# Written-out bodies, another order of small-tile steps and added identity products in a fused four-layer kernel

## The chip, the cores and the metric

The kernel runs on one core of a Trainium2 chip. The metric is device time in microseconds, from one launch that does the whole computation. TensorE (PE) multiplies and writes to PSUM, VectorE (DVE), ScalarE (ACT) and GpSimd (POOL) compute on the results, SyncE (SP) issues the DMAs. PSUM has eight banks here: `bank[0..3]` and the four of `quad`. They are called A0, A1, C0, C1, Q0, Q1, Q2, Q3.

## The reference

Four sublayers, each added to its input and normalized, on x of 8 batch elements x 512 rows x 128 columns (float32):

```python
x = _layernorm(x + _L0_attn_ref(x, Wq, Wk, Wv, Wc, Ltri))        # a: causal linear attention, 16 heads of 8
x = _layernorm(x + _L0_ffn_ref(x, w_gate, w_up, w_down))         # a: FP4-quantized gated FFN, 352 hidden
x = _layernorm(x + _L1_attn_ref(x, w_attn, w_proj))              # b: rotary softmax attention, window 64
x = _layernorm(x + _L1_ffn_ref(x, w1, w2, h1, h2, w3, scales))   # c, d: ternary FFN, 512 hidden, two 512x512 layers
```

The quantized FFN divides each block of 16 values by its largest over 6, rounds to the FP4 grid and scales back, for x and for the hidden. The last FFN is silu(x w1) * (x w2), then gelu of a 512x512 product twice, then w3.

## The kernel before

The unit of work is one batch element: 512 rows, as four tiles of 128. Its steps carry the letter of their part: `a_` (first attention and quantized FFN), `b_` (window attention), `c_` and `d_` (last FFN). Each engine has a table STEPS of functions with these names and runs its own share of a step. The parts of neighbouring elements are interleaved by hand in ORDER (L289): a row (shift, name, arguments) runs step `name` for element i + shift in body i. So body i holds the a-steps of element i + 1 up to its hidden quantization, the rest of a and all of b and c of element i, and the last layer of element i - 1. `body` (L323) walks ORDER; `all_bodies` (L329) writes out body 0, runs bodies 1 to 6 as a hardware loop (`Fori`), and writes out bodies 7 and 8. `first_half` runs the a-steps of element 0 ahead of them. In the loop the counts that waits compare with are worked out in registers.

Engines meet at semaphores alone: `p[...]` counts TensorE's steps, `a[...]` ScalarE's, `v[...]` VectorE's, `l_step[k]` those of layer norm k. Each engine works through its instructions in order, so the place of a step in ORDER says what stands behind what on every engine that has a share in it.

The steps that the text speaks of, in the order of a body (TensorE's line in brackets):

- `c_hidden` / `d_hidden` n, o, part (L1114): layer n (1 or 2), output block o of 128, half of the four input blocks: six products of 512 columns, with high and low parts of both operands (L1127, L1128, L1131). GpSimd subtracts the low part of layer 1's output (L408), ScalarE applies gelu.
- `a_quanth` half, part: VectorE's ten dependent steps for half of the quantized hidden (L593 to L606), two halves one after the other. `a_turnh` half [L949] turns `hid_q`, ScalarE copies it (L495), `a_down` [L957] multiplies by w_down, `a_norm2` and `a_normed2` normalize.
- `a_turn`, `a_proj` [L839, L860 to L868]; `b_turn`, `b_proj`, `b_values`, `b_turnqk`.
- `values` [L846], in `a_values` and `b_values`: 16 chunks x 4 head groups, 64 products of 32 columns, each issued as two with a weight load each. ScalarE copies the four groups (L474, L511).
- `a_scores` t [L898], `a_state` pair [L876, L881], `b_max` t [L991 to L1011], whose maximum VectorE takes (L746, 1.76 us) before the next `b_max` may write the bank.
- `d_out` part [L1139]: the w3 product, 16 products in two parts; `d_norm` is the last layer norm, `d_normed` its output on GpSimd.
- `a_y` part [L910, L915]: 124 products into 32 columns each, in two parts; it waits for ScalarE's copies of a_values. ScalarE copies the result (L479), `a_norm` [L923] projects, VectorE and GpSimd normalize (`a_normed`), `a_quant` quantizes, `a_turnq` [L839] turns.
- `b_turnm`, `b_score` g [L1034 to L1057], for three groups g of chunks into `quad`; ScalarE takes the exponential (L524); b_score g + 1 waits for it, as it writes the same banks. `b_weigh` g [L1078], `b_out` half (VectorE: reciprocal and product, L759, L761), `b_norm` half [L1088], `b_normed` half.
- `a_gate` / `a_up` t [L938, L939; VectorE L703], `c_turn` [L839], which waits for `x3` (L661), `c_gate` o [L1108 to L1112] into banks C0 and C1, with silu on ScalarE and two VectorE products.

## Time and profile before

| | |
|---|---|
| median of 3 runs | 919.38 us (918.84 to 924.0) |
| the profiled execution, its own time | 927.5 us |
| its span, first to last instruction | 925.7 us |
| mean granted TensorE clock | 0.889 |
| TensorE busy, products | 737.4 us, 12,835 |
| VectorE / ScalarE / GpSimd busy | 526.6 / 346.4 / 117.2 us |
| fetched instructions | 108 packets, 1.77 MB |

How the views below are read. A row of the windows gives a stretch (us from the span's start), its length, the busy us and the instruction count in brackets of PE, PE's weight loads, DVE, ACT and POOL (or of PE alone), then the granted clock (1.00 is 2.4 GHz, 0.50 is 1.2 GHz), the DMA share and GB/s; its last row sums the columns. A row of the timeline gives the start, the us that the instructions took from first to last, the engine, the line, the operation, its output and inputs, the count, and in square brackets how long the engine sat idle before it and what released it; "issue" means that nothing in the profile did. A row of the waits gives who waited for whom, the total us, how often, and the longest. A piece of the chain gives its start, its us and what it was. On the page, a row of 40 digits gives tenths in 40 equal slices of the span.

### The profile page before, as it was taken

To read this page: it belongs to the slowest core of one execution; us is meant where nothing else is said; L and a number is where in the kernel's file an instruction comes from. 1 tells how busy PE (TensorE), PEld (TensorE's weight loads), DVE (VectorE), ACT (ScalarE), POOL (GpSimd) and SP (SyncE) were. 2 spreads that over 40 slices of the span, in tenths; PEclk is the share of its full clock that TensorE was granted. 3 is DMA by queue.
4 is the path that set the end of the run, shared out by engine and by line. 5 is a ranking of instruction groups with operands and counts; after the bars stand their busy time and mean duration, and the time that the engine had idled before them with its cause. 6 is when DMAs were issued, how large, how long until landed. Compare 5 with 4: busy or idle time off the path is not lost.

```text
span 925.7 us, 28634 instructions
## 1 busy us (share of the span) xinstructions
PE 737.4 (80%) x12835; PEld 579.6 (63%) x12835; DVE 526.6 (57%) x1049; ACT 346.4 (37%) x561; POOL 117.2 (13%) x138
## 2 busy tenths in 40 slices
PE   2747487789879898889778998889778988977696
PEld 1544366568656676568666776567666866656565
DVE  4244665575557565675558455766559456756320
ACT  1212144345235343435235523434334523523251
POOL 1000000020012101030103001030103000220022
PEclk9755598989889997999889998999799998999789
DMA  6000000000000000000000000000000000000000
...
DMA packets 13492, 10.56 MB, mean 11 GB/s; under 512 B 753, under 2 KB 12097, under 8 KB 13377
## 3 DMA queue, kind: packets, MB, share of 16 engines
...
q8 instruction: 108, 1.77, 0.8%
...
## 4 chain that ended last, share of the span: by engine, by line
PE 50%; issue 20%; DVE 19%; POOL 4%; ACT 4%; SPq 1%; POOLq 0%; DMA 0%; DVEq 0%; ACTq 0%
PE bank L1127 5%; PE bank L1131 4%; PE bank L1128 4%; PE bank L1139 4%; PE bank L898 3%; POOL ln_rs L403 3%; PE bank L957 3%; PE quad L998 3%; PE bank L1108 2%; DVE max_w L746 2%; PE bank L938 2%; PE bank L1112 2%; PE bank L1109 2%; PE bank L860 2%; PE quad L839 2%
## 5 line engine op out<-in xcount | busy, mean ns | idle before, releaser
L1127 PE MATMUL bank<-hid_f,hh_T 128*128 128x512 f32 x256 | 109.0, 426 | 15.8 <-issue 15.8
L1131 PE MATMUL bank<-hid_f,hh_T 128*128 128x512 f32 x256 | 104.0, 406 | 0.6 <-POOL hid_f L408 0.6
L1128 PE MATMUL bank<-hid_f,hh_T 128*128 128x512 f32 x256 | 102.5, 401 | 0.0
L401 POOL TENSOR_TENSOR ln_ve<-ln_mv,eps 128x4 f32<-128x4 f32 (+1 forms) x40 | 7.9, 197 | 635.3 <-DVE ln_mv L652 635.3
L746 DVE TENSOR_REDUCE max_w<-quad 128x16 f32<-128x1536 f32 x32 | 56.3, 1758 | 52.9 <-PE quad L1011 52.9
L1127 PEld LDWEIGHTS bank<-hid_f,hh_T 128*128 128x128 f32 x256 | 49.8, 195 | 29.5 <-issue 19.2
L408 POOL TENSOR_TENSOR hid_f<-shared,hid_f 128x512 fp32r<-128x512 f32 x32 | 44.0, 1382 | 135.2 <-ACT hid_f L533 135.2
L1034 PE MATMUL quad<-qT_w,shared_w 32*128 32x96 f32 (+2 forms) x1024 | 46.6, 341 | 15.7 <-ACT hh_nat L524 14.9
L1131 PEld LDWEIGHTS bank<-hid_f,hh_T 128*128 128x128 f32 x256 | 49.5, 194 | 13.0 <-POOL hid_f L408 1.8
L1034 PEld LDWEIGHTS quad<-qT_w,shared_w 32*128 32x128 f32 x1024 | 42.2, 247 | 23.2 <-ACT hh_nat L524 19.4
L1128 PEld LDWEIGHTS bank<-hid_f,hh_T 128*128 128x128 f32 x256 | 50.0, 195 | 9.6
L524 ACT ACTIVATE hh_nat<-quad 128x1920 f32<-128x1920 f32 x16 | 28.3, 1771 | 54.1 <-PE quad L1057 54.1
L759 DVE RECIPROCAL rope_c<-bank 128x256 f32<-128x256 f32 x16 | 28.1, 1754 | 34.2 <-PE bank L1078 34.2
L488 ACT ACTIVATE shared_w<-bank 128x352 f32<-128x352 f32 x32 | 14.8, 463 | 75.2 <-PE bank L939 75.2
L533 ACT ACTIVATE hid_f<-shared 128x512 fp32r<-128x512 f32 x64 | 40.2, 628 | 5.2 <-DVE shared L777 4.1
L474 ACT ACTIVATE shared<-bank 32x512 f32<-32x512 f32 x32 | 18.8, 588 | 59.9 <-PE bank L846 59.3
L915 PE MATMUL bank<-shared,state_a 128*32 128x32 f32 x960 | 27.4, 231 | 14.8 <-issue 14.8
L685 DVE TENSOR_TENSOR shared<-bank,cst 128x512 f32<-128x512 f32 x32 | 22.0, 691 | 28.4 <-PE bank L898 27.6
L898 PE MATMUL bank<-shared 128*128 128x128 f32 x256 | 33.7, 289 | 5.1 <-ACT shared L468 5.1
L898 PEld LDWEIGHTS bank<-shared 128*128 128x128 f32 x256 | 32.7, 205 | 6.5 <-issue 6.0
L949 PE MATMUL bank<-cst,hid_q 128*128 128x128 f32 (+1 forms) x96 | 16.6, 318 | 24.9 <-DVE hid_q L606 24.8
L403 POOL TENSOR_TENSOR ln_rs<-ln_ve,minus_half 128x4 f32<-128x4 f32 (+1 forms) x40 | 35.3, 883 | 3.1
...
## 6 DMA issues: line engine op xcount, KB each, us to landing
...
```

Of the source, the lines that this page charges most:

```text
L403: nc.gpsimd.tensor_tensor(ln_rs[k][:, tiles], ln_ve[:, k, tiles], minus_half[:, tiles], ALU.pow).then_inc(l_rstd[k], 1)
L408: nc.gpsimd.tensor_tensor(hid_f[1][:, 1, o, :], h_f[:, o, :], hid_f[1][:, 0, o, :], ALU.subtract).then_inc(g_lo, 1)
L524: act.activation(prob[g % 2][:, :, 0:n], quad[:, :, 0:n], ACT.Exp, scale=float(1.0 / np.sqrt(np.float32(HD)))).then_inc(a["exp"], 1)
L533: act.activation(hid_f[layer][:, 0, o, :], h_f[:, n % NK, :], ACT.Copy).then_inc(a["hi"], 1)
L746: dve.tensor_reduce(max_w[:, t, :, :], by_head(quad).rearrange("p r m k n -> p r m (k n)"), AX.X, ALU.max, negate=True).then_inc(v["max"], 1)
L759: dve.reciprocal(den, sums[:, L // 2:L]).then_inc(v["rden"], 1)
L898: last = pe.matmul(bank[SCORE_BANK[t % 2]][:, u * P:(u + 1) * P], kx_a[:, c, :, :].rearrange("p m n -> p (m n)"), qx_a[:, c, :, :].rearran ...
L1034: pe.matmul(quad[:, r, at[k]:at[k + 1]], kx_w[rows, c, :, :].rearrange("p m n -> p (m n)"), qT_w[rows, c * C:c * C + at[k + 1] - at[k]], s ...
L1127: pe.matmul(ps, w[:, 0, k, :], x[:, 0, k, :], start=(k == 0), stop=False)
L1128: pe.matmul(ps, w[:, 1, k, :], x[:, 0, k, :], start=False, stop=False)
L1131: last = pe.matmul(ps, w[:, 0, k, :], x[:, 1, k, :], start=False, stop=(k == NK - 1))
L1139: last = pe.matmul(bank[OUT_BANK][:, t * P:(t + 1) * P], hid2_f[k][:, t * P:(t + 1) * P], w3_T[:, k, :], start=(k == 0 and t == 0), stop=( ...
```

## The change

All nine bodies are written out on TensorE, VectorE, ScalarE and GpSimd, so their wait counts are constants (SyncE keeps its loop). ORDER is written anew. b_values and a_values come in two parts, d_out and a_y in four instead of two; the products are the same. Two new TensorE steps, five rows of ORDER in all, multiply the bf16 identity by itself, four times over 512 columns, into a bank that nothing reads until it is written anew: `f_quad` (three rows) into Q3, `f_ffn` (two rows) into C0 after the last layer norm of the element before has read it.

```diff
-            (-1, "c_hidden", 2, 0, 0), (0, "a_quanth", 1, 1), (-1, "c_hidden", 2, 0, 1), (0, "a_turnh", 1), (0, "a_down"),
-            (1, "a_turn"), (-1, "c_hidden", 2, 1, 0), (1, "a_proj", 0), (-1, "c_hidden", 2, 1, 1),
-            (-1, "d_hidden", 2, 2, 0), (0, "b_turn"), (1, "a_proj", 1), (0, "a_norm2"), (0, "a_normed2"), (0, "b_proj"),
-            (-1, "d_hidden", 2, 2, 1), (0, "b_values"), (-1, "d_hidden", 2, 3, 0), (1, "a_scores", 0), (1, "a_scores", 1),
-            (0, "b_turnqk"), (1, "a_scores", 2), (1, "a_scores", 3), (0, "b_max", 0), (1, "a_state", 0),
-            (-1, "d_hidden", 2, 3, 1), (0, "b_max", 1), (1, "a_state", 1), (-1, "d_out", 0), (0, "b_max", 2),
-            (1, "a_values"), (-1, "d_out", 1), (0, "b_max", 3), (0, "b_split"), (-1, "d_norm"), (1, "a_y", 0),
-            (1, "a_y", 1), (0, "b_turnm"), (1, "a_norm"), (1, "a_normed"), (1, "a_quant"), (0, "b_score", 0),
-            (0, "b_score", 1), (0, "b_weigh", 0), (0, "b_score", 2), (0, "b_weigh", 1), (0, "b_out", 0), (1, "a_turnq"),
-            (0, "b_norm", 0), (0, "b_weigh", 2), (0, "b_normed", 0), (0, "b_out", 1), (1, "a_gate", 0), (1, "a_up", 0),
-            (0, "b_norm", 1), (1, "a_gate", 1), (0, "b_normed", 1), (1, "a_up", 1), (0, "c_turn"), (1, "a_gate", 2),
-            (1, "a_up", 2), (0, "c_gate", 0), (1, "a_gate", 3), (1, "a_up", 3), (0, "c_gate", 1), (0, "c_gate", 2),
-            (0, "c_gate", 3), (0, "c_hidden", 1, 0, 0), (0, "c_hidden", 1, 0, 1), (0, "c_hidden", 1, 1, 0),
-            (0, "c_hidden", 1, 1, 1), (-1, "d_normed"), (0, "c_hidden", 1, 2, 0), (1, "a_quanth", 0, 0),
-            (0, "c_hidden", 1, 2, 1), (1, "a_quanth", 0, 1), (0, "c_hidden", 1, 3, 0), (0, "c_hidden", 1, 3, 1),
-            (1, "a_turnh", 0), (1, "a_quanth", 1, 0),
+            (-1, "c_hidden", 1, 3, 1), (0, "a_quanth", 1, 0), (-1, "c_hidden", 2, 0, 0), (-1, "c_hidden", 2, 0, 1),
+            (0, "a_quanth", 1, 1), (0, "a_turnh", 1), (-1, "c_hidden", 2, 1, 0), (0, "a_down"), (-1, "c_hidden", 2, 1, 1),
+            (1, "a_turn"), (-1, "d_hidden", 2, 2, 0), (-1, "d_hidden", 2, 2, 1), (1, "a_proj", 0), (0, "b_turn"),
+            (1, "a_proj", 1), (0, "a_norm2"), (0, "a_normed2"), (0, "b_proj"), (0, "b_values", 0),
+            (-1, "d_hidden", 2, 3, 0), (0, "b_values", 1), (1, "a_scores", 0), (1, "a_scores", 1), (0, "b_turnqk"),
+            (1, "a_scores", 2), (1, "a_scores", 3), (0, "b_max", 0), (1, "a_state", 0), (-1, "d_hidden", 2, 3, 1),
+            (0, "b_max", 1), (1, "a_state", 1), (-1, "d_out", 0), (1, "a_values", 0), (0, "b_max", 2), (1, "a_values", 1),
+            (-1, "d_out", 1), (0, "b_max", 3), (1, "a_y", 0), (1, "a_y", 1), (-1, "d_out", 2), (0, "b_split"),
+            (-1, "d_out", 3), (1, "a_y", 2), (1, "a_y", 3), (0, "b_turnm"), (-1, "d_norm"), (1, "a_norm"), (1, "a_normed"),
+            (0, "b_score", 0), (0, "f_ffn", 0), (0, "b_score", 1), (0, "b_weigh", 0), (0, "b_score", 2), (1, "a_quant"),
+            (0, "b_weigh", 1), (0, "b_out", 0), (0, "f_ffn", 1), (0, "b_norm", 0), (0, "b_weigh", 2), (0, "b_normed", 0),
+            (0, "b_out", 1), (1, "a_turnq"), (1, "a_gate", 0), (0, "f_quad", 0), (1, "a_up", 0), (0, "b_norm", 1),
+            (1, "a_gate", 1), (0, "f_quad", 1), (0, "f_quad", 2), (0, "b_normed", 1), (1, "a_up", 1), (0, "c_turn"),
+            (1, "a_gate", 2), (0, "c_gate", 0), (1, "a_up", 2), (0, "c_gate", 1), (0, "c_gate", 2), (1, "a_gate", 3),
+            (0, "c_gate", 3), (1, "a_up", 3), (0, "c_hidden", 1, 0, 0), (0, "c_hidden", 1, 0, 1), (0, "c_hidden", 1, 1, 0),
+            (-1, "d_normed"), (0, "c_hidden", 1, 1, 1), (0, "c_hidden", 1, 2, 0), (0, "c_hidden", 1, 2, 1),
+            (0, "c_hidden", 1, 3, 0), (1, "a_quanth", 0, 0), (1, "a_quanth", 0, 1), (1, "a_turnh", 0),
         ]
+        FILL = 4
         NORM_PARTS = (1, 1, 2, 1)
+
+        FILL = 4
...
-        def all_bodies(eng, steps):
-            body(steps, 0)
-            with eng.Fori(1, B - 1) as i:
+        def all_bodies(steps):
+            for i in range(B + 1):
                 body(steps, i)
-            body(steps, B - 1)
-            body(steps, B)
...
-            def values(bank_, xT, wv):
+            def values(bank_, xT, wv, part):
 
-                for c in range(NC):
+                for c in range(part * NC // 2, (part + 1) * NC // 2):
...
-                for c in range(part * NC // 2, (part + 1) * NC // 2):
+                for c in range(part * NC // 4, (part + 1) * NC // 4):
...
+            def fill(ps):
+
+                for _ in range(FILL):
+                    pe.matmul(ps[:, :].rearrange("p (k n) -> p k n", n=P), ident_bf[:, :],
+                              ident_bf[:, :].unsqueeze(1).to_broadcast([P, NT, P]), start=True, stop=True)
+
+            def f_quad(i, n):
+                fill(bank[Q3])
+
+            def f_ffn(i, n):
+                since(pe, l_step[3], 4 * i - 3)
+                fill(bank[C0])
...
-            def d_out(i, part):
-                for k in (2 * part, 2 * part + 1):
...
+            def d_out(i, k):
+                pe.wait_ge(a["gelu2"], NK * i + max(k + 1, 3))
```

ScalarE's share of a_values and b_values waits for the second half, and its share of a_y for the fourth quarter.

## Rows read from the trace of the kernel before

**Rows 1.** the page: busy time, clock by slice, instruction fetches
```profile
PE 737.4 (80%) x12835; PEld 579.6 (63%) x12835; DVE 526.6 (57%) x1049; ACT 346.4 (37%) x561; POOL 117.2 (13%) x138
...
PEclk9755598989889997999889998999799998999789
...
q8 instruction: 108, 1.77, 0.8%
```

**Rows 2.** the page: the chain that ended last, by engine
```profile
PE 50%; issue 20%; DVE 19%; POOL 4%; ACT 4%; SPq 1%; POOLq 0%; DMA 0%; DVEq 0%; ACTq 0%
```

**Rows 3.** the view of waits of TensorE: total us, times, longest
```profile
PE bank L949 <- DVE hid_q L606: 24.8, 14, 7.6
PE bank L1088 <- DVE yT_w L761: 24.1, 16, 3.4
...
PE bank L1127 <- issue: 15.8, 5, 3.4
...
PE bank L915 <- issue: 14.8, 12, 2.0
...
PE bank L1139 <- issue: 9.0, 6, 1.8
```

**Rows 4.** timeline of TensorE at the boundaries to bodies 2 and 7
```profile
303.62 0.49 PE L1127 MATMUL bank<-hid_f,hh_T 128*128 128x512 f32 x1 [3.25 <-issue]
...
308.43 0.87 PE L949 MATMUL bank<-cst,hid_q 128*128 128x128 f32 x6 [0.21 <-DVE hid_q L606]
309.60 2.94 PE L957 MATMUL bank<-down_T,shared_w 128*128 128x128 f32 x24 [0.31 <-ACT shared_w L495]
...
819.50 1.52 PE L949 MATMUL bank<-cst,hid_q 128*128 128x128 f32 x6 [4.56 <-DVE hid_q L606]
821.01 3.86 PE L957 MATMUL bank<-down_T,shared_w 128*128 128x128 f32 x24
```

**Rows 5.** windows, b_score 0 to c_turn: body 0, 1, 6, sum of 1 to 6
```profile
151.00:173.17 22.17, 15.38 (x477) 12.16 (x477) 16.35 (x46) 8.21 (x8) 2.99 (x6) 1.00 0.05 15
...
252.32:278.50 26.18, 19.70 (x478) 15.77 (x477) 16.35 (x46) 8.21 (x8) 2.99 (x6) 0.79 0.01 3
...
764.88:790.00 25.12, 18.65 (x477) 14.88 (x476) 16.35 (x46) 8.21 (x8) 2.99 (x6) 0.86 0.01 3
sum 153.96, PE 114.85 PEld 92.06 DVE 98.10 ACT 49.26 POOL 17.92; mean PE 19.14 PEld 15.34 DVE 16.35 ACT 8.21 POOL 2.99
```

**Rows 6.** windows of TensorE, body 2, and its timeline in a_y
```profile
333.50:353.50 20.00, 16.25 (x688) 0.96 0.02 5
...
351.96 0.28 PE L915 MATMUL bank<-shared,state_a 128*32 128x32 f32 x2 [2.00 <-issue]
```

**Rows 7.** timeline of VectorE: first and last of 20 steps of a_quanth
```profile
392.19 0.88 DVE L593 TENSOR_REDUCE q_amax<-shared_w 128x44 f32<-128x704 f32 x1
...
409.33 0.89 DVE L606 TENSOR_TENSOR hid_q<-hh_nat,q_sc 128x704 f32<-128x704 f32 x1
```

**Rows 8.** windows: two waits of body 2, then c_gate of bodies 0, 2, 7
```profile
366.00:380.52 14.52, 9.93 (x294) 7.49 (x288) 8.27 (x22) 4.67 (x6) 1.78 (x4) 1.00 0.01 3
...
173.17:184.19 11.02, 10.94 (x36) 7.07 (x36) 5.57 (x9) 5.36 (x10) 0.00 (x0) 0.85 0.00 0
380.52:390.01 9.49, 9.40 (x36) 5.92 (x37) 5.57 (x9) 5.45 (x10) 0.00 (x0) 1.00 0.00 0
880.30:891.04 10.74, 10.01 (x28) 6.67 (x29) 4.14 (x6) 5.78 (x9) 0.00 (x0) 0.65 0.00 0
```

**Rows 9.** the chain in order of time: start us, us, what
```profile
415.01 0.23 PE bank L1127
```

**Rows 10.** timeline of TensorE, body 2, from b_score 1 to c_turn
```profile
359.11 2.46 PE L1034 MATMUL quad<-qT_w,shared_w 32*128 32x96 f32 x40 [1.86 <-ACT hh_nat L524]
...
376.73 0.71 PE L1088 MATMUL bank<-a_T,yT_w 128*128 128x128 f32 x4 [2.02 <-DVE yT_w L761]
...
380.52 0.66 PE L839 MATMUL bank<-cst,x 128*128 128x128 f32 x4 [1.90 <-DVE x L661]
```

More of the change, by code:

```diff
@@ L972, in b_proj, with b_values @@
                     last.then_inc(p["qk"], 1)
[L974 to L975 removed]
+            def b_values(i, part):
+                values(bank[VW_BANK], xT_w, a1_T[:, 2, :], part).then_inc(p["vxw"], 1)
             def b_turnqk(i):
@@ L1147, in _ @@
                      "b_turnm": b_turnm, "b_score": b_score, "b_weigh": b_weigh, "b_norm": b_norm,
-                     "c_turn": c_turn, "c_gate": c_gate, "c_hidden": c_hidden, "d_hidden": c_hidden, "d_out": d_out}
+                     "c_turn": c_turn, "c_gate": c_gate, "c_hidden": c_hidden, "d_hidden": c_hidden, "d_out": d_out,
+                     "f_quad": f_quad, "f_ffn": f_ffn}
             pe.wait_ge(out0_copied, 1)
```

39 lines of the change are left out of this document (20 added, 19 removed).

## The prediction

> **What bounds the kernel now.** I read the page first. TensorE is busy 80% of the span, no other engine is above 57%, and the clock row shows digits of 5 to 7 tenths once or twice in each body [rows 1]. The chain that ended last goes half of its way over TensorE, a fifth over "issue" (nothing that the profile shows was waited for) and a fifth over VectorE [rows 2]. So TensorE sets the time in most stretches, but not by its work alone. The view of waits then names its pauses [rows 3]: `hid_q` (the turn of the quantized hidden, a_turnh), `yT_w` (b_norm), and three groups with the releaser "issue": L1127, L915 and L1139. A body takes some 102 us (the a_turnh at 308.43 and the one at 819.50 [rows 4] are five bodies apart: 511.07 / 5 = 102.2). I cut a body into four stretches and ask in each which wait ends last.
>
> From b_score 0 to c_turn. In body 0 this stretch takes 22.17 us, all of it at 2.4 GHz; in bodies 1 to 6 it takes 25 to 26.3 us at a mean granted clock of 0.79 or 0.86, with the same instruction counts and the same VectorE, ScalarE and GpSimd time to 0.01 us; the six sum to 153.96 us [rows 5]. Only the clock differs, so it costs 153.96 - 6 x 22.17 = 20.9 us.
>
> From a_turnh 1 to a_norm TensorE is mostly busy, yet stops in the middle of a step, with no semaphore in front: 2.00 us in a_y [rows 6], 14.8 and 9.0 us in all at L915 and L1139 [rows 3]. The page counts 108 instruction fetches of 1.77 MB: 16.4 KB each [rows 1]. From 333.5 to 353.5 the core moved 5 GB/s, 100 KB or about six such fetches, while TensorE issued 688 products and as many weight loads; no data transfer is due there [rows 6]. Dense small products need some 70 bytes of program each 15 ns, about what the fetches bring. I take these pauses for fetches that come too late.
>
> From c_turn to a_turnh 1 TensorE works on c_gate and c_hidden, but the stretch ends when VectorE has quantized the hidden: 20 steps from 392.19 to 410.22 [rows 7], 18.0 us, and a_turnh 1 starts at 410.45. The "issue" pause at the loop's jump, 3.25 us at 303.62, lies inside: after it the twelve c_hidden products run at 1.2 GHz for most of their time, and TensorE then still waits 0.21 us for `hid_q` [rows 4].
>
> **The change part by part.** The profiled execution took 927.5 us; the sum is a difference against it and is taken off the median of 919.4 us, which lies 0.9% below, so it carries over to within 1% of itself.
>
> *Bodies written out.* It removes five taken jumps and the 15.8 us of issue behind them [rows 3]. What is late next is `hid_q`. The last boundary is already written out, as body 7 follows the loop: there c_turn (790.00, the end of a stretch in [rows 5]) to a_turnh 1 (819.50) takes 29.50 us against 308.43 - 278.50 = 29.93 us in a loop body, a gain of 0.43 us, and TensorE waits 4.56 us for `hid_q` [rows 4]. The clock then falls, and a_turnh 1 with a_down takes 821.01 + 3.86 - 819.50 = 5.37 us, in the loop 309.60 + 2.94 - 308.43 = 4.11 us [rows 4]: 1.26 us lost. So this part alone is worth -0.43 + 1.26 = +0.8 us at each of five boundaries. The trace agrees with half of a rule of the Trainium skill: "Runtime: NRT & Kernel Launch" (Instruction fetch mechanics) says that a taken branch out of the fetched pages stalls for a fetch and that kernels therefore prefer full unrolling; the stall is there, and by the rule 15.8 us would go, but what follows it waits for VectorE.
>
> *The order at the boundary.* c_hidden 1,3,1 goes behind a_turnh 0. VectorE's two quantizations stay back to back, so the end doesn't move; TensorE's wait is split: by estimate the 42 c_hidden products ahead of a_turnh 0, from 390.01 [rows 8] at 0.23 us each [rows 9], end at 399.7, some 1.7 us before VectorE's first ten steps do, and the 18 behind it end some 3.6 us before the second ten. A shorter pause makes a fall of the clock less likely: I count half of the 1.26 us. c_hidden 2,1,0 now stands ahead of a_down and covers its 0.31 us wait for ScalarE [rows 4]. a_up 3 moves behind c_gate 3 on VectorE, which adds up to 0.5 us, and a_gate 3 behind c_gate 2 covers as much of c_gate's waits for ScalarE; I count these at zero. Together 5 x (0.63 - 0.43) - 7 x 0.31 = -1 us; bounds -4.3 (no fall, all else kept) and +4.2 (as at the last boundary).
>
> *Small-tile steps in parts.* Nothing is removed: the 64 products of each values step, the 124 of a_y and the 16 of d_out are issued as before. If the fetches were always in flight, they would carry the stretch of [rows 6] almost without a pause (20 us and six fetches, of which TensorE is busy 16.25 us); the pauses come because 128 records of a values step or 248 of a_y follow each other with nothing long between. Now a half of a values step, a quarter of d_out, b_max 3 and quarters of a_y alternate. Against it: d_hidden 2,2,1 leaves this stretch for an earlier place, and three new short waits stand there (a_values 0 for a_state's `v["sta"]`, b_max 3 for VectorE's maximum, a_y 0 for ScalarE's copies, about 0.3 us each), though a wait lets a fetch catch up. Ends: none of the 23.8 us at L915 and L1139 goes, or all of it. I take two fifths, -9 us, nearer to the low end since the number of fetches stays.
>
> *Identity products.* f_ffn 0 sits between b_score 0 and b_score 1, where TensorE waits 1.86 us for the exponential; f_ffn 1 before b_norm 0, where a_turnq stood; f_quad 0 before b_norm 1, which waits 2.02 us for `yT_w`; f_quad 1 and 2 before c_turn, which waits 1.90 us for `x` [rows 10]. Each issues four products of 512 columns. The trace has no bf16 product of that size; the nearest row, a 512-column product of c_hidden at 2.4 GHz, takes 0.23 us on the chain [rows 9], so a step is 0.92 us, or 1.84 us at 1.2 GHz. At the high level all of it hides: 0.92 in 1.86, 0.92 in 2.02, 1.84 in 1.90. f_quad 0 is the tightest, since a_turnq now stands behind b_weigh 2 and a_gate 0 needs its ScalarE copy (about 1.2 us later than before), which leaves about 0.8 us of the wait, so that 0.1 us may show. Their worth is the clock. In bodies 1 to 6 it falls after the pause in a_y or in the wait behind b_score 0, and b_score 1 and b_weigh 0 run at half speed: b_score 1's group of 40 takes 2.46 us [rows 10]. Of the 20.9 us the three slower bodies (26.2 us against 25.1) lose some 3.4 us ahead of f_ffn 0, which it can't reach. Of the other 17.5 us I take four fifths, -14 us; ends 0 and -20.9. a_norm, which now follows more long products, I give -2 us (ends 0 and -4.5).
>
> *First and last body.* After body 0's c_turn the c_gate stretch takes 11.02 us at 0.85, a loop body's 9.49 at 1.00: -1.5 us, as f_quad 1 and 2 fill the wait ahead of it. Body 7, with no a-steps beside it, takes 10.74 us at 0.65 [rows 8] with less work in it; I take -3 us (ends 0 and -6.5).
>
> Sum: -1 - 9 - 14 - 2 - 1.5 - 3 = -30.5 us; 919.4 - 30.5 = **889 us**.
>
> By the same section of the Trainium skill's "Runtime: NRT & Kernel Launch", crossing a 16 KiB page of program costs little, as the refill is mostly hidden. The 2.00 us pause beside the fetches speaks against it here; by the rule the parts would bring nothing, and the time would be 898 us.
>
> **The rivals.**
>
> *The products don't hold the clock.* For it: the loop's c_hidden products at 303.62 were long and dense and still ran at 1.2 GHz first [rows 4], and the fall often comes in a_y, ahead of any filler. Against it: body 0 shows the whole stretch at 1.00 without fillers [rows 5]. Then only the parts, the boundary and half of the rest remain: 919.4 - 9 - 1 - 2 = 907 us.
>
> *The fetches stay the limit.* As many bytes must come; the pauses only move. With the clock not held either, 917 us; with it held, 898 us (inside my range).
>
> *Pauses and low clock both go.* 919.4 - 20.9 - 23.8 - 4.5 (a_norm) - 5.5 (boundary and ends) = 865 us. For it: the two feed each other, as the fall follows the pause.
>
> *The fillers come late (slower).* Where the clock is low at f_quad 0, 1 and 2, they take 1.84 us each: about 1 us past b_norm 1's release and 3.68 - 1.90 = 1.8 us past c_turn's, 2.8 us in each of eight bodies, 22 us; with the boundary at +4 us and nothing gained from the parts: 945 us, and from about half of this on (over 928 us) slower. It decides at the granted clock between b_weigh 2 and c_turn. Against it: from 366.00 to 390.01 the granted clock is 1.00, through both waits [rows 8].
>
> *Written out, the jumps' 15.8 us go in full*: VectorE's chain would have to be shorter by as much, through the register steps for the wait counts that fall away. 889 - 15 = 874 us. The last boundary (29.50 against 29.93 us) speaks against it. That is what the unrolling rule named above would make of the time.
>
> **How the numbers follow.** The forecast (877 to 900 us) gets 0.45, clock not held 0.20, fetches the limit and no clock 0.10, both gone 0.11, unrolling in full 0.04, fillers late 0.10. A measurement of this kernel tells about 1% from no change: 910.2 and 928.6 us. Faster takes the forecast, both gone, unrolling and more than half of "not held": 0.72; slower takes the late fillers and a little of the mixed cases: 0.12; the same 0.16. The range leaves out the far ends of both sides: **866 to 919 us**.
>
> **What would show it.** Right: b_score 0 to c_turn near 22 to 23 us with a granted clock above 0.95 in most bodies; "issue" idle at L915 and L1139 together at 10 to 17 us; no issue pause at L1127, but `hid_q` waits of 2 to 4 us at both a_turnh; the waits for `yT_w` and `x` shrunk by what the fillers take, with b_norm 1 and c_turn starting no later after b_weigh 2. Wrong: the clock still at 0.8 in that stretch, TensorE's filler ending after `yT_w` or `x` were ready, more "issue" in the values steps than before, or a c_turn to a_turnh 1 above 30 us.

## The result, and the profile after

The changed kernel took 896.2 us (median of 4 runs, 894.8 to 900.2), the kernel before 919.1 us in the same comparison: a ratio of 0.972 (95%: 0.968 to 0.976), 22.9 us less. Measured once more in a later comparison the ratio was 0.966 (0.962 to 0.971). The profiled execution of after took 894.8 us (span 893.0), that of before 927.5 us (span 925.7): 32.7 us of span. Ratios and intervals are formed from fast runs alone: one run of e10_one_filler below (903.6 us, over 1.5% above the fastest of its kernel) counts as slow and is left out.

In after, the lines up to L1088 of before stand four later (L915 is L919). L1099 is the filler, L1144 the first product of c_hidden (L1127 in before), L1155 that of d_out (L1139).

The page of after, busy time, clock by slice and instruction fetches, to be held against [rows 1], and the chain against [rows 2]:

```profile
PE 746.9 (84%) x12995; PEld 567.9 (64%) x12995; DVE 531.4 (60%) x1049; ACT 348.0 (39%) x561; POOL 119.9 (13%) x138
...
PEclk9855599999999999999999999989999999999999
...
q8 instruction: 102, 1.67, 0.8%
...
PE 58%; DVE 26%; ACT 8%; issue 4%; POOL 2%; SPq 1%; DMA 0%; POOLq 0%; DVEq 0%; ACTq 0%
```

The 160 products more are the fillers, five steps of four in eight bodies. Behind its first five digits, the start, the clock row holds one digit below 9, where that of before holds twelve. "issue" has nearly left the chain (20% to 4%), and VectorE stands there with 26% instead of 19%.

I cut both executions at the same four steps of a body and sum over bodies 1 to 6; the starts come from the timelines of TensorE (us):

| | a_turnh 1 to a_norm | a_norm to b_score 0 | b_score 0 to c_turn | c_turn to a_turnh 1 | ahead of body 1's a_turnh 1 | behind the last | span |
|---|---|---|---|---|---|---|---|
| before | 272.3 | 11.0 | 154.0 | 179.1 | 203.1 | 106.2 | 925.7 |
| after | 265.6 | 6.5 | 135.1 | 183.9 | 199.6 | 102.2 | 893.0 |
| difference | -6.7 | -4.5 | -18.9 | +4.8 | -3.5 | -4.0 | -32.7 |

So more than half of the gain lies in one stretch, and one stretch became longer. First the gain: the windows from b_score 0 to c_turn, bodies 1 and 2, and the sum over bodies 0 to 6 (that in [rows 5] is over bodies 1 to 6):

```profile
...
246.38:268.79 22.41, 19.98 (x497) 14.03 (x496) 16.34 (x46) 8.32 (x8) 2.99 (x6) 1.00 0.01 3
345.69:368.44 22.75, 19.85 (x497) 14.16 (x497) 16.34 (x46) 8.32 (x8) 2.99 (x6) 1.00 0.02 4
...
sum 157.45, PE 139.76 PEld 98.92 DVE 114.42 ACT 58.27 POOL 20.92; mean PE 19.97 PEld 14.13 DVE 16.35 ACT 8.32 POOL 2.99
```

Bodies 0 to 6 now run this stretch at 2.4 GHz (clock 1.00 in each; body 7 has 0.93), in 22.5 us in the mean (157.45 / 7), with 20 products more: 0.3 us above body 0 of before, which had no filler and a clock of 1.00. The timeline of TensorE in body 2 shows how they fit, beside [rows 10]:

```profile
345.69 1.37 PE L1038 MATMUL quad<-qT_w,shared_w 32*128 32x96 f32 x40
...
347.33 1.04 PE L1099 MATMUL bank<-ident_bf 128*128 128x512 bf16 x4
349.27 0.92 PE L1038 MATMUL quad<-qT_w,shared_w 32*128 32x96 f32 x24 [0.90 <-ACT hh_nat L528]
...
363.81 1.03 PE L1099 MATMUL quad<-ident_bf 128*128 128x512 bf16 x4
364.67 0.69 PE L1092 MATMUL bank<-a_T,yT_w 128*128 128x128 f32 x4
...
366.38 1.89 PE L1099 MATMUL quad<-ident_bf 128*128 128x512 bf16 x8
368.44 0.66 PE L843 MATMUL bank<-cst,x 128*128 128x128 f32 x4 [0.17 <-DVE x L665]
```

f_ffn 0 leaves 0.90 us of the wait behind b_score 0, which was 1.86 us. b_score 1 then starts at full speed: in [rows 10] 40 of its products took 2.46 us, b_score 0's 40 here take 1.37 us. f_quad 0 ends about when `yT_w` is ready: VectorE has written it at 364.59 us (364.17 + 0.42), and b_norm 1 starts behind the filler at 364.67 with no wait shown. f_quad 1 and 2 leave 0.17 us of c_turn's 1.90 us. Four products take 1.03 to 1.04 us, eight 1.89 us.

The waits of TensorE, after, against [rows 3]:

```profile
PE bank L953 <- DVE hid_q L610: 38.6, 15, 7.6
...
PE bank L919 <- issue: 6.1, 5, 1.9
...
PE bank L1092 <- DVE yT_w L765: 5.1, 6, 2.4
...
PE bank L850 <- issue: 3.4, 4, 1.7
...
PE bank L1082 <- issue: 3.1, 3, 1.1
```

`yT_w` fell from 24.1 to 5.1 us, and the pauses without a cause in the profile from 23.8 us in two groups to 15.9 us in five: these three, L914 with 2.0 us and L1155 with 1.3 us. At the two lines of before alone (now L919 and L1155) they are 7.4 us; the values steps (L850) have 3.4 us, where before had none. `hid_q` rose from 24.8 to 38.6 us: the 15.8 us of issue at the jumps [rows 3] are gone, and most of them have come back here.

Now the loss. Windows from c_turn to a_turnh 1 in body 2, first of before, then of after:

```profile
380.52:410.45 29.93, 25.83 (x103) 18.44 (x103) 24.38 (x32) 14.79 (x26) 8.74 (x6) 0.94 0.06 19
```

```profile
368.44:399.11 30.67, 26.18 (x103) 18.99 (x103) 25.20 (x32) 14.76 (x26) 8.96 (x6) 0.94 0.06 17
```

VectorE's 32 instructions of the stretch are the same, but take 25.2 us instead of 24.4. The timelines of VectorE and GpSimd in body 2 of after name the place:

```profile
379.41 0.52 DVE L707 TENSOR_TENSOR shared_w<-bank,shared_w 128x352 f32<-128x352 f32 x1
...
380.45 0.88 DVE L597 TENSOR_REDUCE q_amax<-shared_w 128x44 f32<-128x704 f32 x1
...
384.50 1.25 DVE L603 TENSOR_SCALAR hh_nat<-hh_nat 128x704 f32<-128x704 f32 x1
385.78 1.61 DVE L607 SCALAR_TENSOR_TENSOR shared<-hh_nat 128x704 f32<-128x704 f32 x1
387.43 1.86 DVE L608 TENSOR_TENSOR hh_nat<-shared,hh_nat 128x704 f32<-128x704 f32 x1
...
394.50 0.53 DVE L603 TENSOR_SCALAR hh_nat<-hh_nat 128x704 f32<-128x704 f32 x1
395.06 0.89 DVE L607 SCALAR_TENSOR_TENSOR shared<-hh_nat 128x704 f32<-128x704 f32 x1
395.99 0.89 DVE L608 TENSOR_TENSOR hh_nat<-shared,hh_nat 128x704 f32<-128x704 f32 x1
...
398.16 0.89 DVE L610 TENSOR_TENSOR hid_q<-hh_nat,q_sc 128x704 f32<-128x704 f32 x1
```

```profile
...
384.05 1.32 POOL L414 TENSOR_TENSOR x_out<-x_out,ln_mv 128x512 f32<-128x512 f32 x1
385.45 1.20 POOL L417 TENSOR_TENSOR x_out<-x_out,ln_rs 128x512 f32<-128x512 f32 x1
386.61 3.79 POOL L408 TENSOR_TENSOR hid_f<-shared,hid_f 128x512 fp32r<-128x512 f32 x2
```

The three steps at 384.50 to 389.29, beside GpSimd's two instructions of d_normed (L414, L417) and its low parts (L408), take 1.25, 1.61 and 1.86 us; ten steps later the same three, with GpSimd idle, take 0.53, 0.89 and 0.89 us. The chain starts 12.0 us behind c_turn (before: 392.19 - 380.52 = 11.7 us, [rows 7, 8]) and takes 399.05 - 380.45 = 18.6 us (before 18.0): 0.9 us in this body, less 0.17 us by which a_turnh 1 follows its end more closely; some 0.8 us in each. The later start fits a_up 3 (L707 at 379.41), which now stands on VectorE right ahead of the chain; in before it was done at 386.04, among the c_gate steps.

TensorE meanwhile waits (timeline, body 2):

```profile
391.43 1.54 PE L953 MATMUL bank<-cst,hid_q 128*128 128x128 f32 x6 [3.49 <-DVE hid_q L610]
...
399.11 0.88 PE L953 MATMUL bank<-cst,hid_q 128*128 128x128 f32 x6 [0.47 <-DVE hid_q L610]
```

Behind the wait of 3.49 us the clock falls for a while (a_turnh 0 takes 1.54 us, a_turnh 1 0.88), but TensorE has time there: a_turnh 1 waits for VectorE again, and by then the high level is back.

### The profile page after: what moved, and what is told of

It is laid out like the page before. It is cut to its first block, busy times and chain, and to the rows that moved or that the text cites. A ratio compares the mean times of both kernels' runs of the same rounds, so it can differ in the third digit from the quotient of the medians.

```text
span 893.0 us, 28135 instructions
## 1 busy us (share of the span) xinstructions
PE 746.9 (84%) x12995; PEld 567.9 (64%) x12995; DVE 531.4 (60%) x1049; ACT 348.0 (39%) x561; POOL 119.9 (13%) x138
## 4 chain that ended last, share of the span: by engine, by line
PE 58%; DVE 26%; ACT 8%; issue 4%; POOL 2%; SPq 1%; DMA 0%; POOLq 0%; DVEq 0%; ACTq 0%
PE bank L902 4%; PE bank L1144 3%; PE quad L1038 3%; PE bank L1148 3%; PE bank L1145 3%; PE bank L1155 3%; PE quad L1002 3%; PE bank L961 3%; PE bank L1082 3%; DVE hh_nat L608 2%; PE bank L942 2%; DVE shared L607 2%; PE bank L1125 2%; PE bank L943 2%; PE bank L919 2%
## 5 line engine op out<-in xcount | busy, mean ns | idle before, releaser
L1144 PE MATMUL bank<-hid_f,hh_T 128*128 128x512 f32 x256 | 109.6, 428 | 0.6
L408 POOL TENSOR_TENSOR hid_f<-shared,hid_f 128x512 fp32r<-128x512 f32 x32 | 52.5, 1647 | 163.3 <-ACT hid_f L537 163.3
L1148 PEld LDWEIGHTS bank<-hid_f,hh_T 128*128 128x128 f32 x256 | 50.8, 198 | 17.9 <-POOL hid_f L408 5.9
L1144 PEld LDWEIGHTS bank<-hid_f,hh_T 128*128 128x128 f32 x256 | 50.8, 199 | 13.6 <-ACT shared L541 3.9
L1145 PEld LDWEIGHTS bank<-hid_f,hh_T 128*128 128x128 f32 x256 | 50.9, 199 | 9.3
L953 PE MATMUL bank<-cst,hid_q 128*128 128x128 f32 (+1 forms) x96 | 17.5, 330 | 38.6 <-DVE hid_q L610 38.6
L1038 PE MATMUL quad<-qT_w,shared_w 32*128 32x96 f32 (+2 forms) x1024 | 35.1, 276 | 8.5 <-ACT hh_nat L528 7.2
L528 ACT ACTIVATE hh_nat<-quad 128x1920 f32<-128x1920 f32 x16 | 28.3, 1771 | 35.6 <-PE quad L1061 35.6
L781 DVE SCALAR_TENSOR_TENSOR shared<-bank,s_cols,shared 128x512 f32<-128x512 f32 x32 | 24.0, 751 | 30.1 <-ACT shared L541 20.5
L953 PEld LDWEIGHTS bank<-cst,hid_q 128*128 128x128 f32 (+1 forms) x96 | 12.4, 160 | 45.4 <-DVE hid_q L610 45.3
L1038 PEld LDWEIGHTS quad<-qT_w,shared_w 32*128 32x128 f32 x1024 | 31.4, 186 | 15.4 <-ACT hh_nat L528 11.1
L560 ACT ACTIVATE shared<-bank,s_cols 128x512 f32<-128x512 f32 x32 | 22.0, 688 | 36.6 <-PE bank L1148 35.6
L942 PE MATMUL bank<-gate_T,shared 128*128 128x352 f32 x64 | 28.3, 527 | 8.8 <-ACT shared L486 5.5
```

The costliest lines, as they stand in the source:

```text
L408: nc.gpsimd.tensor_tensor(hid_f[1][:, 1, o, :], h_f[:, o, :], hid_f[1][:, 0, o, :], ALU.subtract).then_inc(g_lo, 1)
L528: act.activation(prob[g % 2][:, :, 0:n], quad[:, :, 0:n], ACT.Exp, scale=float(1.0 / np.sqrt(np.float32(HD)))).then_inc(a["exp"], 1)
L942: pe.matmul(bank[GATE_BANK][:, 0:I4], lhs, gate_T[:, 0:I4], start=True, stop=True)
L953: last = pe.transpose(bank[TURNH_BANK[t]][0:w, k * P:(k + 1) * P], hid4_q[:, t, k * P:k * P + w], ident)
L1038: pe.matmul(quad[:, r, at[k]:at[k + 1]], kx_w[rows, c, :, :].rearrange("p m n -> p (m n)"), qT_w[rows, c * C:c * C + at[k + 1] - at[k]], s ...
L1144: pe.matmul(ps, w[:, 0, k, :], x[:, 0, k, :], start=(k == 0), stop=False)
```

## The experiments

In the diffs, rows of ORDER are shortened to the steps that matter, and "..." marks what is left out. Every kernel has line numbers of its own. Ratios are to the kernel before, run beside each kernel on the same chip; the medians of before were 922.5 us for e1 to e4, 923.8 us for e5 to e8 and 926.0 us for e9 to e12. The sums by stretch are of the same kind as above (bodies 1 to 6), each from one profiled execution:

| | a_turnh 1 to a_norm | a_norm to b_score 0 | b_score 0 to c_turn | c_turn to a_turnh 1 | span |
|---|---|---|---|---|---|
| e1_no_fill | 265.0 | 6.5 | 140.8 | 183.8 | 907.8 |
| e2_written_out | 275.7 | 8.4 | 146.3 | 179.6 | 916.9 |
| e3_loop | 259.1 | 6.5 | 133.6 | 195.4 | 899.4 |
| e4_whole_steps | 268.6 | 9.3 | 137.6 | 183.8 | 901.9 |
| e5_normed_early | 265.7 | 6.5 | 134.2 | 173.7 | 880.8 |
| e6_first_filler | 261.0 | 6.5 | 133.6 | 190.4 | 893.2 |
| e7_fill_alone | 266.3 | 8.4 | 137.1 | 180.2 | 894.5 |
| e8_fill_twice | 261.2 | 7.1 | 148.0 | 183.6 | 904.6 |
| e9_old_order | 266.0 | 7.4 | 135.0 | 171.4 | 884.3 |
| e10_one_filler | 270.0 | 6.5 | 133.5 | 176.6 | 893.7 |
| e11_again | 265.8 | 6.5 | 133.6 | 184.0 | 893.1 |
| e12_quant_early | 267.5 | 6.5 | 134.4 | 167.2 | 872.1 |

**The fillers taken out** of the changed kernel.

```diff
-            (0, "b_score", 0), (0, "f_ffn", 0), (0, "b_score", 1), (0, "b_weigh", 0), (0, "b_score", 2), (1, "a_quant"),
-            (0, "b_weigh", 1), (0, "b_out", 0), (0, "f_ffn", 1), (0, "b_norm", 0), (0, "b_weigh", 2), (0, "b_normed", 0),
-            (0, "b_out", 1), (1, "a_turnq"), (1, "a_gate", 0), (0, "f_quad", 0), (1, "a_up", 0), (0, "b_norm", 1),
-            (1, "a_gate", 1), (0, "f_quad", 1), (0, "f_quad", 2), (0, "b_normed", 1), (1, "a_up", 1), (0, "c_turn"),
+            (0, "b_score", 0), (0, "b_score", 1), (0, "b_weigh", 0), (0, "b_score", 2), (1, "a_quant"),
+            (0, "b_weigh", 1), (0, "b_out", 0), (0, "b_norm", 0), (0, "b_weigh", 2), (0, "b_normed", 0),
+            (0, "b_out", 1), (1, "a_turnq"), (1, "a_gate", 0), (1, "a_up", 0), (0, "b_norm", 1),
+            (1, "a_gate", 1), (0, "b_normed", 1), (1, "a_up", 1), (0, "c_turn"),
```

> The changed kernel without its five rows of identity products; all else as in it. If these products hold the clock (main theory), the granted clock between b_score 0 and c_gate falls again to 0.8 to 0.9 and that stretch goes from about 23.9 back to 26 to 27.6 us in most of seven bodies: 904 to 916 us. If the new order alone holds it (rival: the fall followed the pause in a_y, which got shorter), the stretch stays near 24 us and the time at 893 to 899 us.

Measured: 907.3 us (905.7 to 909.6), ratio 0.983 (0.976 to 0.989). The windows from b_score 0 to c_turn, bodies 0 and 2:

```profile
153.06:177.39 24.33, 17.70 (x478) 14.17 (x477) 16.35 (x46) 8.32 (x8) 2.99 (x6) 0.90 0.05 14
...
354.04:377.83 23.79, 17.17 (x478) 13.82 (x477) 16.35 (x46) 8.32 (x8) 2.99 (x6) 0.93 0.01 3
```

The clock falls again and the time is where the theory put it, but in bodies 1 to 6 the stretch is longer by 5.7 us only: without fillers it runs at 0.93 here (at 1.00 in body 1), not at the 0.79 and 0.86 of [rows 5], and a_norm to b_score 0 keeps its 6.5 us. So without fillers 13.2 of the 18.9 us that the stretch gained are there too.

**The bodies written out, alone**, in the kernel before.

```diff
-            body(steps, 0)
-            with eng.Fori(1, B - 1) as i:
+            for i in range(B + 1):
                 body(steps, i)
-            body(steps, B - 1)
-            body(steps, B)
```

> The kernel before with its bodies written out and nothing else. Main theory: VectorE's quantization sets the end of the boundary, so the jump's pause of 3.2 us turns into a wait for hid_q of 4 to 5 us at a_turnh 1, and a_turnh 1 with a_down runs at 1.2 GHz behind it: 0 to +1 us at each of five boundaries, 919 to 925 us. Rival (the jump is paid in full): five times 3.2 us go, 901 to 905 us.

Measured: 918.1 us (912.8 to 924.2), ratio 0.994 (0.990 to 0.998). The boundary does what the theory said: c_turn to a_turnh 1 stays at 179.6 us, and the waits for `hid_q` take over from the jump (44.8 us in all):

```profile
305.93 1.54 PE L946 MATMUL bank<-cst,hid_q 128*128 128x128 f32 x6 [4.37 <-DVE hid_q L603]
307.46 3.79 PE L954 MATMUL bank<-down_T,shared_w 128*128 128x128 f32 x24
```

The 4.37 us and the slow a_down behind it are those of the last boundary in [rows 4], and a_turnh 1 to a_norm grows by 3.4 us. The time is still a little less, not more: in the two profiled executions b_score 0 to c_turn lost 7.7 us of low clock, which no theory had. How much of this is due to the writing out was not separated. The rival in which the 15.8 us go in full falls.

**The loop put back** into the changed kernel (the reverse of that diff).

> The changed kernel with bodies 1 to 6 in the hardware loop again. The jump's pause of about 3.2 us now comes behind a_turnh 0, where only some 0.8 us of waiting is left ahead of a_turnh 1. Main theory: 2 to 3 us more at each of five boundaries, 906 to 912 us. Rival (the jump is hidden behind VectorE there too): 894 to 899 us.

Measured: 901.5 us (899.7 to 904.6), ratio 0.978 (0.971 to 0.984). c_turn to a_turnh 1 is 11.5 us longer, by the jumps (L1147 is c_hidden behind the jump, L853 the values steps):

```profile
PE bank L1147 <- issue: 12.8, 5, 3.0
...
PE bank L853 <- issue: 7.0, 7, 1.4
```

That part is as expected; the total is not, because a_turnh 1 to a_norm is 6.5 us shorter. The pauses without a cause in it come to 10.6 us (L853, and 3.3 and 0.3 us at a_y) against after's 12.8, and the granted clock is 1.00 in all six bodies, where after has 0.96 in two. The interval overlaps that of after, so it is not shown that the loop costs anything in total. Why a loop has fewer pauses was not tried.

**The parts put together again**, side by side, in the changed kernel.

```diff
-            (-1, "d_hidden", 2, 3, 0), (0, "b_values", 1),
+            (0, "b_values", 1), (-1, "d_hidden", 2, 3, 0),
...
-            (0, "b_max", 1), (1, "a_state", 1), (-1, "d_out", 0), (1, "a_values", 0), (0, "b_max", 2), (1, "a_values", 1),
-            (-1, "d_out", 1), (0, "b_max", 3), (1, "a_y", 0), (1, "a_y", 1), (-1, "d_out", 2), (0, "b_split"),
-            (-1, "d_out", 3), (1, "a_y", 2), (1, "a_y", 3),
+            (0, "b_max", 1), (1, "a_state", 1), (-1, "d_out", 0), (-1, "d_out", 1), (0, "b_max", 2), (1, "a_values", 0),
+            (1, "a_values", 1), (-1, "d_out", 2), (-1, "d_out", 3), (0, "b_max", 3), (0, "b_split"),
+            (1, "a_y", 0), (1, "a_y", 1), (1, "a_y", 2), (1, "a_y", 3),
```

> The changed kernel with the parts put together again: both halves of b_values and of a_values side by side, d_out in two pairs, the four quarters of a_y side by side, at about the places that they had before; fillers and bodies as in the changed kernel. Main theory (late fetches behind dense small products): issue pauses at the a_y, values and d_out lines grow from about 13 to 20 us or more and a_turnh 1 to a_norm from 44.3 to 45.3 us and more: 900 to 906 us. Rival (the fetch count sets the sum of the pauses, the parts only move them): 894 to 898 us.

Measured: 900.4 us (898.1 to 903.8), ratio 0.975 (0.969 to 0.981): in the expected range, but the interval overlaps that of after. In the profile the pauses are back:

```profile
PE bank L919 <- issue: 12.1, 7, 2.3
PE bank L850 <- issue: 5.7, 4, 2.1
```

With 5.1 us at L914 that is 22.9 us against 11.5 us in the same groups of after. The stretch is only 3.0 us longer, though, the two behind it 2.8 and 2.5 us. In the windows of a_turnh 1 to a_norm TensorE is busy 247.3 us here and 252.5 us in after, with the same products, so what the parts save in pauses they seem to lose in part to products that take longer between other steps. The 3.0 us are no more than other edits bring: in the nine kernels with the parts the stretch takes 259.1 to 270.0 us. The two behind it do stand out: with the parts, a_norm to b_score 0 takes 6.5 to 7.1 us, and b_score 0 to c_turn, where a filler of four stands, 133.5 to 135.1 us.

**d_normed moved** away from VectorE's chain, to directly behind c_turn, with one wait more on GpSimd, for layer norm 2's steps of the same body.

```diff
-            (1, "a_up", 1), (0, "c_turn"),
+            (1, "a_up", 1), (0, "c_turn"), (-1, "d_normed"),
...
-            (-1, "d_normed"), (0, "c_hidden", 1, 1, 1),
+            (0, "c_hidden", 1, 1, 1),
...
+                if i + 1 < B:
+                    pool.wait_ge(l_step[2], 8 * (i + 1) + 8)
```

> The changed kernel with GpSimd's d_normed moved from behind c_hidden 1,1,0 to behind c_turn, where it waits for x3 and so works beside c_gate and not beside VectorE's quantization. Theory: GpSimd's two sums of d_normed stretch VectorE's steps there (the chain of 20 steps takes 18.6 us, without d_normed in body 0 of the kernel before 16.4), and that chain ends the boundary: 1.6 to 2.2 us less from c_gate to a_turnh 1 in each of seven bodies, 881 to 886 us. Rival (GpSimd's low parts alone stretch them, or TensorE is the bound): 894 to 898 us.

Measured: 883.1 us (881.6 to 884.1), ratio 0.958 (0.954 to 0.962), as expected. The window from c_turn to a_turnh 1, body 2:

```profile
364.93:394.26 29.33, 26.16 (x102) 18.85 (x102) 23.87 (x32) 14.72 (x26) 7.97 (x6) 0.94 0.06 18
```

VectorE's same 32 instructions take 23.9 us instead of 25.2 (22.8 in body 1), and the six stretches are 10.2 us shorter. The steps that had taken 1.25 and 1.61 us (now L605 and L609) are back at 0.53 and 0.89 us; the one after them still takes 1.86 us, beside a low part. This shows that the stretch is VectorE's, and that GpSimd beside it costs the time. The move gains more than the change had lost, since d_normed stretched the chain in before too (18.0 us; 16.4 in body 0 of before, which has no d_normed). It agrees with the Trainium skill, "SBUF — State Buffer" (Who interferes with whom): VectorE and GpSimd share a pair of ports, and one of two instructions that both need it waits until the other is done.

**One filler of five** in the changed kernel (f_ffn 0).

```diff
-            (0, "f_ffn", 1), (0, "b_norm", 0),
+            (0, "b_norm", 0),
...
-            (0, "f_quad", 0), (1, "a_up", 0), (0, "b_norm", 1),
-            (1, "a_gate", 1), (0, "f_quad", 1), (0, "f_quad", 2), (0, "b_normed", 1),
+            (1, "a_up", 0), (0, "b_norm", 1),
+            (1, "a_gate", 1), (0, "b_normed", 1),
```

> The changed kernel with one of its five filler rows, f_ffn 0 behind b_score 0. If that one holds the clock through b_score 1 and b_weigh 0 and the others hold nothing, b_score 0 to c_gate stays near 24 us: 895 to 900 us. If the clock is lost in the waits that f_ffn 1 and f_quad filled, the time is near that without fillers: 903 to 908 us.

Measured: 893.6 us (888.3 to 896.4), ratio 0.968 (0.962 to 0.974): no different from after. b_score 0 to c_turn takes 133.6 us, all at 1.00, where e1_no_fill took 140.8, so f_ffn 0 alone held its clock; the waits for `yT_w` (16.9 us) and `x` (16.4 us) are long again. But c_turn to a_turnh 1 is 6.5 us longer. Its window and the start of c_gate in body 2:

```profile
366.62:398.90 32.28, 27.82 (x103) 19.97 (x103) 25.20 (x32) 14.76 (x26) 8.95 (x6) 0.89 0.06 17
```

```profile
366.62 0.66 PE L843 MATMUL bank<-cst,x 128*128 128x128 f32 x4 [1.90 <-DVE x L665]
368.82 1.15 PE L1125 MATMUL bank<-xT_f,w_T 128*128 128x512 f32 x1
```

Behind the full wait of 1.90 us the first c_gate products run at half speed (1.15 us; the same product in after, at 369.89, takes 0.66), and VectorE's chain, which starts 13.6 us behind c_turn (380.24 - 366.62) instead of 12.0, ends later by as much. That is some 1.6 us in four of the six bodies, and points to f_quad 1 and 2, which stood in that wait. The total lies below both expectations and doesn't show it, because a_turnh 1 to a_norm is 4.6 us shorter here. In e1_no_fill, with no filler, the stretch takes 183.8 us: there the low clock lay ahead of c_turn.

**The fillers alone**, in the loop and the order of before.

```diff
+            (1, "a_y", 1), (0, "b_turnm"), (1, "a_norm"), (1, "a_normed"), (1, "a_quant"), (0, "b_score", 0), (0, "f_ffn", 0),
+            (0, "b_score", 1), (0, "b_weigh", 0), (0, "b_score", 2), (0, "b_weigh", 1), (0, "b_out", 0), (1, "a_turnq"), (0, "f_ffn", 1),
+            (0, "b_norm", 0), (0, "b_weigh", 2), (0, "b_normed", 0), (0, "b_out", 1), (1, "a_gate", 0), (0, "f_quad", 0), (1, "a_up", 0),
+            (0, "b_norm", 1), (1, "a_gate", 1), (0, "f_quad", 1), (0, "f_quad", 2), (0, "b_normed", 1), (1, "a_up", 1), (0, "c_turn"),
```

> The kernel before, in its loop and its order, with the five filler rows at the same waits (f_ffn 1 behind a_turnq). If the fillers alone hold the clock, b_score 0 to c_gate goes from 27.1 to 24 to 25 us: 901 to 909 us. If the fall comes from the pause in a_y, ahead of them, most of it stays: 912 to 919 us.

Measured: 897.0 us (896.0 to 899.2), ratio 0.974 (0.969 to 0.979), better than expected and next to the whole change. Body 1 from b_score 0 to c_turn, and waits:

```profile
246.39:270.38 23.99, 22.12 (x498) 15.28 (x497) 16.36 (x46) 8.22 (x8) 3.00 (x6) 0.90 0.01 3
```

```profile
PE bank L1142 <- issue: 15.5, 5, 3.4
PE bank L917 <- issue: 12.8, 8, 2.1
```

The jump's pauses (L1142) and most of those of a_y (L917) are there. The 9.0 us of before at d_out are gone, but 7.2 us now stand at the values steps (L848), which had none, though neither step was edited. And yet the time is close to the changed kernel's. Body 1 and another run the stretch at 0.90 and 0.91, the other four at 1.00.

**Fillers of twice the length** in the changed kernel, for the rival in which they come late.

```diff
-        FILL = 4
+        FILL = 8
```

> The changed kernel with eight products in a filler in place of four. A filler then takes 1.73 us at 2.4 GHz (estimate from four in 0.87): f_quad 0 would end about 0.8 us after yT_w is ready and f_quad 1 and 2 about 1.6 us after x is, 2.4 us in each of eight bodies: 911 to 918 us. If the fillers were free at any length, 894 to 898 us.

Measured: 907.0 us (905.6 to 908.5), ratio 0.984 (0.979 to 0.990). The timeline of TensorE in body 2:

```profile
368.88 3.62 PE L1099 MATMUL quad<-ident_bf 128*128 128x512 bf16 x16
372.33 0.60 PE L843 MATMUL bank<-cst,x 128*128 128x128 f32 x4
```

c_turn no longer waits: the 3.62 us fill more than the wait. The stretch takes 148.0 us, 2.1 us more in each body than in after, at a clock of 1.00. The price that the rival gave the late fillers is right in kind; the total is below its range since a_turnh 1 to a_norm is shorter here, as in e3_loop.

**The order of before, with fillers and d_normed moved.** This is e7_fill_alone with the move of e5_normed_early, in the loop.

> The kernel before, in its loop and its order, with the five filler rows and with d_normed behind c_turn as in e5: so e5 without the new order, the parts and the written-out bodies. If these three have no worth of their own beside the fillers (as e7 suggests), 882 to 887 us, like e5; if they are worth the 5 us of e3 or the 4 us of e4, 888 to 894 us. The boundary speaks for the second: a jump's pause of 3 us hides less behind a chain of VectorE that is 1.6 us shorter.

Measured: 891.8 us (886.2 to 896.7), ratio 0.965 (0.961 to 0.969). The second expectation is met: beside the 0.958 of e5_normed_early the new order, the parts and the writing out are worth some 0.7%, with intervals that just touch. The timeline of TensorE at the boundary behind body 2:

```profile
389.42 0.79 PE L1144 MATMUL bank<-hid_f,hh_T 128*128 128x512 f32 x1 [2.72 <-issue]
...
394.01 0.87 PE L953 MATMUL bank<-cst,hid_q 128*128 128x128 f32 x6
```

The jump's pause is there (14.0 us in five), and a_turnh 1 follows VectorE's chain, which ends at 393.78 us (392.89 + 0.89), with no wait shown: the two engines are about level. c_turn to a_turnh 1 is 2.3 us shorter than in e5_normed_early all the same, so in these two executions the 0.7% do not lie at the jump.

**One filler with d_normed moved**: e5_normed_early with f_ffn 0 only.

> e5 with f_ffn 0 alone of the five filler rows. If the other four hold nothing (as e6 suggests), 879 to 885 us; if they keep the clock through the waits for yT_w and x, some 5 us more than e5, 886 to 891 us.

Measured: 895.0 us (885.9 to 903.6), ratio 0.963 (0.958 to 0.969): above both ranges and with a wide spread, from 885.9 us at a clock of 0.941 to 895.6 us at 0.936 in the runs that the ratio takes, where the six runs of e5_normed_early lie within 2.6 us. The intervals overlap, so this alone is not clear; c_turn to a_turnh 1 is 2.9 us longer than there, on the side of e6_first_filler. More of the difference lies elsewhere: 4.3 us in a_turnh 1 to a_norm and 5.9 us ahead of body 1's a_turnh 1 (204.5 against 198.6), and why is open.

**The change again**, as a control.

> The changed kernel once more, on the chip of the other three, so that they can be set against it there: 893 to 899 us, and a ratio to the kernel before of 0.968 to 0.977.

Measured: 894.7 us (888.2 to 897.7), ratio 0.966 (0.962 to 0.971); the stretches are those of after within 1.5 us.

**Six of VectorE's twenty quantization steps earlier**: e5_normed_early with the first part of a_quanth 0 moved to directly behind d_normed.

```diff
+            (0, "c_turn"), (-1, "d_normed"), (1, "a_quanth", 0, 0),
...
-            (0, "c_hidden", 1, 3, 0), (1, "a_quanth", 0, 0), (1, "a_quanth", 0, 1), (1, "a_turnh", 0),
+            (0, "c_hidden", 1, 3, 0), (1, "a_quanth", 0, 1), (1, "a_turnh", 0),
```

> e5 with the first six of VectorE's twenty quantization steps (3.5 us) moved from behind c_gate to behind c_turn, where VectorE idles some 3.8 us between its c_gate steps. Theory: the chain of VectorE still ends the boundary, so c_gate to a_turnh 1 gets 1.5 to 3 us shorter in each of seven bodies, less what c_gate 1 waits: 865 to 876 us. Rival (c_gate's products wait for VectorE as long as the chain gains, or TensorE is the bound): 881 to 886 us.

Measured: 872.9 us (870.3 to 874.9), ratio 0.943 (0.939 to 0.947), in the expected range and the fastest of all. Body 2 from c_turn to a_turnh 1, and two waits (L1127 is c_gate here, L955 a_turnh):

```profile
359.26:386.68 27.42, 24.14 (x102) 17.89 (x103) 21.91 (x32) 14.34 (x25) 8.89 (x6) 1.00 0.07 19
```

```profile
PE bank L1127 <- DVE shared L783: 14.4, 7, 2.1
...
PE bank L955 <- DVE hid_q L612: 9.1, 2, 5.1
```

`hid_q` has gone from 33.8 us in e5_normed_early (38.6 in after) to 9.1 us; c_gate now waits some 2 us in each body for VectorE, which works on the quantization first.

## Why the prediction came out as it did

The time lies in the predicted range, 7 us above the forecast's value, and the mechanism that carried the forecast, the clock, is the right one. Several steps missed, and they made up for each other: that the sum of -30.5 us lies near the -32.7 us between the two profiled executions is in part luck.

- *The clock, -14 us: right mechanism, too small.* The stretch gained 18.9 us of 20.9 us possible. Fillers alone bring most of the gain (0.974, e7_fill_alone), and taking them out of the changed kernel costs 1.1 to 1.7% (0.983 against 0.972 and 0.966; the interval touches that of the first and is clear of the second). "Not held" is out. a_norm to b_score 0, ahead of every filler of its body, lost 4.5 us where I had -2. It keeps this without fillers (6.5 us in e1_no_fill) and only in part with fillers alone (8.4 us in e7_fill_alone) or without the parts (9.3 us in e4_whole_steps), so it points to the parts.
- *The clock row was misread:* I read 5 to 7 tenths once or twice in each body. Behind the start, the row of [rows 1] has a 7 three times and an 8 nine times in all. The 20.9 us rest on [rows 5], not on it.
- *Clock and order, added up in my sum, overlap.* Without fillers the rest has a ratio of 0.983; on top of the fillers it adds 0.2 to 0.8%, with intervals that overlap. With either, b_score 0 to c_turn goes from 154.0 us to 140.8 or 137.1, with both to 135.1: they act on the same time at low clock.
- *Parts, -9 us: not shown as I had argued it.* The pauses fell from 23.8 to 15.9 us, but at L915 and L1139, for which I had named 10 to 17 us, they are 7.4 us, and the values steps have more of them than before, which I had named as a sign of being wrong. The stretch lost 6.7 us, but e7_fill_alone loses 6.0 us there without any parts. Putting the parts together again (e4_whole_steps) costs 3.0 us there, within what other edits bring, and 5.3 us of mostly low clock in the two stretches behind it. e9_old_order, without the parts as well, does not repeat that in full (7.4 and 135.0 us), and the medians (0.975 against 0.972 and 0.966) are not clear of the noise: what the parts are worth stays open.
- *The boundary, -1 us: wrong sign.* c_turn to a_turnh 1 is 4.8 us longer in six bodies, beyond the +4.2 us that I had as the upper end, and above 30 us in all six, another sign that I had named for being wrong. My step "VectorE's two quantizations stay back to back, so the end doesn't move" failed: it took VectorE's steps to be as long as before and did not ask what GpSimd would do beside them. a_up 3 behind c_gate 3, which I had at up to 0.5 us and counted at zero, goes with a chain that starts 0.3 us later. The split of the wait, which I put at 1.7 and 3.6 us, came out as 3.49 and 0.47 us: the first half of the chain is the one that GpSimd stretches.
- *Written out, alone +0.8 us for each boundary:* the boundary is as described (e2_written_out), the stretch behind it grew by 3.4 us in six bodies, but the total is 0.6% less; in the profiled execution the clock fell less often later in the body. The 15.8 us that the unrolling rule of the Trainium skill ("Runtime: NRT & Kernel Launch", Instruction fetch mechanics) would give did not come: the stall is there (15.8 us in before), and VectorE's chain is right behind it. Whether the jump costs its time with the chain out of the way is open; e9_old_order does not show it at the boundary.
- *First and last body, -1.5 and -3 us:* measured -3.5 and -4.0 us ahead of and behind the six. Where I had put them, behind c_turn of bodies 0 and 7, lie 1.7 us (29.9 to 28.3 us) and 2.1 us (45.4 to 43.3 us) of these.
- *The fetches stay the limit, with the clock held (898 us):* in microseconds this rival lies nearer to the result than my 889 us. The pauses did fall, by 7.9 us; how much of that came through was not separated.
- *Fillers late:* not at four products (b_norm 1 starts 0.08 us behind `yT_w`, c_turn still waits 0.17 us); e8_fill_twice gives the price, 2.1 us in each body.
- *"It carries over to within 1% of itself": this step failed.* The sum of -30.5 us was made against the profiled execution and comes near there: 927.5 - 30.5 = 897.0 us beside 894.8. I took it off the median of three runs, 919.4 us. In the later comparisons 35 runs of before spread from 913.2 us at a clock of 0.907 to 930.9 us at 0.886, so, as I read it, the profiled execution (0.889) had more low clock to lose than a run of 919 us. Beside the 926.0 us of before in e11_again the gain is 31.3 us.

I read the pauses without a cause as fetches that come late; no experiment shows it. The timeline of TensorE in body 2 of after, and the DMA view of 330 to 343 us (40 slices of 0.325 us), in which nothing moves but three fetches:

```profile
336.91 0.30 PE L919 MATMUL bank<-shared,state_a 128*32 128x32 f32 x5
338.94 0.30 PE L919 MATMUL bank<-shared,state_a 128*32 128x32 f32 x3 [1.73 <-issue]
```

```profile
GB/s 0 0 0 0 0 0 0 0 0 50 0 0 0 0 0 0 0 0 0 0 50 0 0 0 0 0 0 0 0 0 50 0 0 0 0 0 0 0 0 0
```

The second fetch appears at 336.5 us, the pause runs from 337.2 to 338.9 us, among dense small products; the first and the third come without one. Of the 102 fetches the five groups of waits show 16 such pauses, 1.0 us in the mean. The rule of the Trainium skill that I weighed, "Runtime: NRT & Kernel Launch" (Instruction fetch mechanics), by which crossing a page of program is mostly hidden, agrees with this in most crossings and, if these pauses are fetches, not in these 16. By the rule the parts bring nothing; the 3.0 us of e4_whole_steps in their stretch do not decide against it.

What stays open: whether f_ffn 1 and f_quad 0 are needed (no run took them out alone); what part of the higher clock in e1_no_fill is due to the order, since e2_written_out had one too with the old order; and why a_turnh 1 to a_norm, with the same steps, takes 259.1 us in e3_loop, 261.0 in e6_first_filler and 265.6 in after. The pauses follow the place of the code in the program, I think; that they moved from d_out to the values steps in e7_fill_alone fits this, but no run tried it by itself.
